# Order of the first filter taps' work in a sequence-kernel and LoRA block: tables by four heads, one load of t, moved angle steps

### What is the reference?

```python
dtA = (-jnp.exp(log_A_real) + 1j * A_imag) * dt[:, None]
Cs = Cc * (jnp.exp(dtA) - 1.0) / A
K = 2.0 * jnp.einsum('hn,hnl->hl', Cs, jnp.exp(dtA[:, :, None] * jnp.arange(512))).real
mask = jnp.arange(512) < length[:, None]
u_m = x * mask[:, None, :]
y = irfft(rfft(u_m, 1024) * rfft(K, 1024), 1024)[..., :512]
y = (y + u_m * D[:, None]) * mask[:, None, :]
ffn = y @ W_base.T + b_base
z = jnp.einsum('bth,erh->bter', y, lora_A[active])
contribs = jnp.einsum('bter,eor->bteo', z, lora_B[active]) * 2.0
alpha = softmax(log(prior[active] + 1e-12) + (y @ router_W.T + router_b)[..., active])
out = x + ffn + jnp.einsum('bteo,bte->bto', contribs, alpha)
```

### Which lines change?

The last steps of the tables of heads 0 to 7 are done for heads 0 to 3 and then for heads 4 to 7, and TensorE multiplies each group's tables when they are there. The taps of heads 0 to 3 are added up ahead of the fine table of heads 4 to 7 and of the mask. The tile t of head 0 comes as one load, not as two. The remainder of t of head 0 is taken after one step of the late fine angles, and the other three steps of these go to later places, two of them into steps 0 and 1. The late fine sines go from step 0 to step 1. ScalarE makes 13 of the late coarse angles (11 before) and GpSimd 11, and two pairs of them are placed around the split of t of head 1. Of the idle products of TensorE, 4 fewer stand ahead of the first convolution and 2 fewer in it.

```diff
@@ -18,14 +18,14 @@
 GH = P // COARSE
 G = H // GH
 BATCHES = ((0, 8), (8, H))
-MIDDLE = 19
+MIDDLE = 21
 ET, E, R = 16, 4, 8
 HALF = L // 2
 Z0, LG0 = HALF, HALF + E * R
 WIDE = L + E * R + E
 KB = HALF + E * R + E
 LORA_K = 3 * E * R + 2
-WARM_UP, FILL, EARLY = 8, 2, 10
+WARM_UP, EARLY = 4, 10
 FAR0 = 6
 KROW = P + L
 SCALING = 16.0 / 8.0
@@ -187,8 +187,7 @@
         k_done, k_ready = sem("k_done"), sem("k_ready")
         k_stored = [sem(f"k_stored{n}") for n in range(3)]
         coarse_ready, late_coarse_ready = sem("coarse_ready"), sem("late_coarse_ready")
-        first_block_loaded, first_block_hi, first_block_lo = (
-            sem("first_block_loaded"), sem("first_block_hi"), sem("first_block_lo"))
+        first_block_hi, first_block_lo = sem("first_block_hi"), sem("first_block_lo")
         pick_ready, picked, pick_used = sem("pick_ready"), sem("picked"), sem("pick_used")
         prior_ready, w_hi_ready, w_ready, mask_ready = (
             sem("prior_ready"), sem("w_hi_ready"), sem("w_ready"), sem("mask_ready"))
@@ -262,7 +261,6 @@
             sp.wait_ge(zeros_ready, 1)
             sp.dma_start(kpad[:, 0:P], zeros[:, :]).then_inc(zeros_stored, 16)
 
-            row = kpad[0:1, :]
             for g in range(2):
                 sp.wait_ge(k_ready, g + 1)
                 rows = kpad[g * GH:(g + 1) * GH, P:].rearrange("h (a b) -> h a b", b=FINE)
@@ -276,10 +274,7 @@
 
             sp.wait_ge(zeros_stored, 16)
             sp.wait_ge(k_stored[0], 16)
-            sp.dma_start(t_raw[:, 0, 0:P], bass.AP(row.tensor, row.offset + 1, [[1, P], [1, P]])).then_inc(
-                first_block_loaded, 16)
-            sp.dma_start(t_raw[:, 0, P:], bass.AP(row.tensor, row.offset + 1 + P, [[1, P], [1, L - P]])).then_inc(
-                t_loaded[0], 16)
+            load_t(0, 0)
             load_t(1, 1)
 
             def step(s, p, inner):
@@ -470,15 +465,16 @@
             act.wait_ge(picked, 2)
             A.activation(lora_b[0:3 * E * R, :], pick_ps[0:3 * E * R, :], ACT.Copy, scale=SCALING).then_inc(lora_b_hi, 1)
             A.activation(lora_b[LORA_K - 2:LORA_K, :], b_raw[LORA_K - 2:LORA_K, :], ACT.Copy).then_inc(lora_b_hi, 1)
-            coarse_angles(BATCHES[1][0], MIDDLE - 4)
+            coarse_angles(BATCHES[1][0], MIDDLE - 6)
             act.wait_ge(picked, 3)
             A.activation(w_hi[:, :, L:], pick_a_ps, ACT.Copy).then_inc(w_hi_ready, 1)
-            coarse_angles(MIDDLE - 4, MIDDLE)
-            act.wait_ge(first_block_loaded, 16)
+            coarse_angles(MIDDLE - 6, MIDDLE - 4)
+            act.wait_ge(t_loaded[0], 16)
             A.activation(t_hi[:, 0, 0:P], t_raw[:, 0, 0:P], ACT.Copy).then_inc(first_block_hi, 1)
-            act.wait_ge(t_loaded[0], 16)
             A.activation(t_hi[:, 0, P:], t_raw[:, 0, P:], ACT.Copy).then_inc(t_hi_ready, 1)
+            coarse_angles(MIDDLE - 4, MIDDLE - 2)
             split_t(1, 1, 16)
+            coarse_angles(MIDDLE - 2, MIDDLE)
 
             def step(s, p, inner):
                 q = 1 - p
@@ -521,9 +517,8 @@
                     if inner or s >= 2:
                         act.wait_ge(ffn_done, 2 * s - 2)
                     nc.scalar.activation(c_hi[:, p], conv_ps[:, p], ACT.Copy).then_inc(c_hi_ready, 1)
-                if not inner and s == 0:
+                if not inner and s == 1:
                     fine_sines(1)
-                if not inner and s == 1:
                     coarse_sines(1)
 
             steps(act, step, 0, H + 2)
@@ -704,22 +699,30 @@
 
             after(t_p)
             dve.wait_ge(sin_ready, 1)
-            t_f = did(fine_rotate(hs))
+            front, back = slice(0, GH), slice(GH, 2 * GH)
+            dve.wait_ge(d_loaded, 16)
+            dve.wait_ge(len_loaded, 16)
+            t_f = did(fine_rotate(front))
             dve.wait_ge(sin_ready, 2)
             dve.wait_ge(amp_c_ready, 1)
-            coarse_side(hs).then_inc(table_ready, 1)
+            coarse_side(front).then_inc(table_ready, 1)
             after(t_f)
-            t_f = did(fine_join(hs))
+            t_f = did(fine_join(front))
             after(t_f)
-            fine_side(hs).then_inc(table_ready, 1)
-            dve.wait_ge(len_loaded, 16)
+            fine_side(front).then_inc(table_ready, 1)
+            t_f = did(fine_rotate(back))
+            coarse_side(back).then_inc(table_ready, 1)
+            after(t_f)
+            t_f = did(fine_join(back))
+            dve.wait_ge(k_done, 1)
+            V.tensor_tensor(k_sb[:, 0], first_k_ps[0], d_lag0[:, 0], ALU.add).then_inc(k_ready, 1)
+            after(t_f)
+            fine_side(back).then_inc(table_ready, 1)
             V.tensor_tensor(mask[:, :, :], len_i[:, :].rearrange("p (o b) -> p o b", o=1).broadcast_to([P, J, B]),
                             const[:, C_STEP:C_STEP + J].rearrange("p (j o) -> p j o", o=1).broadcast_to([P, J, B]),
                             ALU.is_gt).then_inc(mask_ready, 1)
-            dve.wait_ge(d_loaded, 16)
-            for g in range(2):
-                dve.wait_ge(k_done, g + 1)
-                V.tensor_tensor(k_sb[:, g], first_k_ps[g], d_lag0[:, g], ALU.add).then_inc(k_ready, 1)
+            dve.wait_ge(k_done, 2)
+            V.tensor_tensor(k_sb[:, 1], first_k_ps[1], d_lag0[:, 1], ALU.add).then_inc(k_ready, 1)
             dve.wait_ge(u_hi_ready, 1)
             V.tensor_tensor(u_lo[:, 0], u_raw[:, 0], u_hi[:, 0].bitcast(f32), ALU.subtract).then_inc(u_lo_ready, 1)
 
@@ -733,14 +736,10 @@
             dve.wait_ge(first_block_hi, 1)
             V.tensor_tensor(t_lo[:, 0, 0:P], t_raw[:, 0, 0:P], t_hi[:, 0, 0:P].bitcast(f32), ALU.subtract).then_inc(first_block_lo, 1)
             t_f = did(fine_turns(late))
-            after(t_f)
-            t_f = did(fine_offset(late))
-            after(t_f)
-            t_f = did(fine_whole(late))
             dve.wait_ge(t_hi_ready, 1)
             V.tensor_tensor(t_lo[:, 0, P:], t_raw[:, 0, P:], t_hi[:, 0, P:].bitcast(f32), ALU.subtract).then_inc(t_lo_ready, 1)
             after(t_f)
-            fine_rest(late).then_inc(ang_ready, 1)
+            table_step = [did(fine_offset(late))]
 
             dve.wait_ge(mask_ready, 1)
             dve.wait_ge(bias_ready, 1)
@@ -804,8 +803,11 @@
                     if not inner and s == 0:
                         dve.wait_ge(t_hi_ready, 2)
                         V.tensor_tensor(t_lo[:, 1], t_raw[:, 1], t_hi[:, 1].bitcast(f32), ALU.subtract).then_inc(t_lo_ready, 1)
+                        after(table_step[0])
+                        table_step[0] = did(fine_whole(late))
                     if not inner and s == 1:
                         after(table_step[0])
+                        fine_rest(late).then_inc(ang_ready, 1)
                         coarse_rest(late).then_inc(ang_ready, 1)
                     if not inner and s == 2:
                         dve.wait_ge(sin_ready, 3)
@@ -834,7 +836,6 @@
                     after(table_step[0])
                     table_step[0] = did(fine_join(late))
 
-            table_step = [0]
             steps(dve, step, 0, H + 3)
 
 
@@ -865,8 +866,8 @@
             pe.wait_ge(warm_ready, 1)
             warm_up(EARLY)
 
-            pe.wait_ge(table_ready, 2)
             for g in range(2):
+                pe.wait_ge(table_ready, 2 * g + 2)
                 k_products(first_k_ps[g].rearrange("p (g b) -> p g b", g=1), g, g + 1)
 
 
@@ -890,7 +891,6 @@
                 part(t_hi, u_lo, 0, start=False, stop=False)
                 pe.wait_ge(first_block_lo, 1)
                 part(t_lo, u_hi, 0, start=False, stop=False)
-                warm_up(FILL)
                 pe.wait_ge(t_hi_ready, 1)
                 for d in range(1, J):
                     part(t_hi, u_hi, d, start=False, stop=False)
@@ -994,7 +994,7 @@
             for s in range(2, 2 * LOOP[0]):
                 step(s, s % 2, False)
                 if s == 4:
-                    pe.wait_ge(table_ready, 4)
+                    pe.wait_ge(table_ready, 6)
                     k_products(late_k_ps, 2, G)
             pe.wait_ge(k_ready, 3)
             steps(pe, step, 2 * LOOP[0], H + 2)
```

### What did one profiled run look like?

One profiled execution on the slowest core, in us unless ns is written; L12 is line 12 of the kernel. 1 busy time (PEld: TensorE's weight loads), 2 busy tenths in 40 slices (PEclk: granted clock), 3 DMA queues, 4 the chain that ended last, 5 costly groups with the idle time before them and its releaser, 6 DMA issues.

```text
span 196.8 us, 4605 instructions
## 1 busy us (share of the span) xinstructions
PE 183.9 (93%) x1336; PEld 174.1 (88%) x1336; DVE 140.9 (72%) x417; ACT 98.4 (50%) x293; POOL 94.0 (48%) x97
## 2 busy tenths in 40 slices
PE   0499899899999999999999999999999999999992
PEld 0368789799999999999999999999999999999981
DVE  4999997877566766667777666676666666667753
ACT  2779467455436544444445555445545544444330
POOL 5549474955244544555555555444444444555000
PEclk9999999999999999999999999999999999999999
DMA  3810484484288767675666566666666665643332
GB/s 112 308 82 14 151 263 114 127 258 153 68 270 281 242 193 218 179 219 170 219 189 199 187 213 205 194 190 202 213 213 213 207 208 184 217 145 107 108 110 107
DMA packets 21093, 35.68 MB, mean 181 GB/s; under 512 B 3498, under 2 KB 4554, under 8 KB 20956
## 3 DMA queue, kind: packets, MB, share of 16 engines
q1 hardware_dynamic: 21084, 35.57, 57.9%
HBM read 27.09 MB, written 8.47 MB: 181 GB/s over the span
## 4 chain that ended last, share of the span: by engine, by line
PE 76%; DVE 17%; ACT 2%; issue 2%; DMA 1%; DVEq 0%
PE ffn_ps L931 45%; PE conv_ps L917 23%; PE ffn_ps L950 4%; DVE w_lo L730 2%; PE zt_ps L941 2%; PE pick_ps L912 2%; DVE conv_ps L802 1%; DVE ang_c L594 1%; DMA modes<-modes_in 1%; DVE o_sb L762 1%; DVE ex_q L564 1%; ACT L498 1%; DVE sin_f L691 1%; DVE sin_f L688 1%; ACT c_hi L523 1%
## 5 line engine op out<-in xcount | busy, mean ns | idle before, releaser
L931 PE MATMUL ffn_ps<-w_hi,c_hi 128*128 128x256 f32 (+1 forms) x256 | 78.4, 306 | 0.7 <-DVE o_sb L762 0.7
L387 POOL TENSOR_TENSOR u_split<-u_raw,u_split 128x512 fp32r<-128x512 f32 x31 | 41.0, 1322 | 75.2 <-ACT u_split L440 75.2
L931 PE MATMUL ffn_ps<-w_hi,c_lo 128*128 128x256 f32 (+1 forms) x256 | 74.0, 289 | 0.0
L931 PE MATMUL ffn_ps<-w_lo,c_hi 128*128 128x256 f32 (+1 forms) x256 | 73.8, 288 | 0.0
L931 PEld LDWEIGHTS ffn_ps<-w_hi,c_hi 128*128 128x128 f32 x256 | 48.1, 188 | 1.2 <-issue 1.0
L931 PEld LDWEIGHTS ffn_ps<-w_lo,c_hi 128*128 128x128 f32 x256 | 48.4, 189 | 0.0
L931 PEld LDWEIGHTS ffn_ps<-w_hi,c_lo 128*128 128x128 f32 x256 | 48.2, 188 | 0.0
L823 DVE TENSOR_TENSOR c_lo<-conv_ps,c_hi 128x512 fp32r<-128x512 f32 x32 | 22.1, 691 | 29.4 <-ACT c_hi L523 29.4
L391 POOL TENSOR_TENSOR t_lo<-t_raw,t_hi 128x512 fp32r<-128x512 f32 x30 | 40.0, 1335 | 0.6 <-ACT t_hi L444 0.6
L917 PE MATMUL conv_ps<-u_split,t_hi 128*128 128x512 f32 (+2 forms) x196 | 38.9, 335 | 0.0
L917 PEld LDWEIGHTS conv_ps<-u_split,t_hi 128*128 128x128 f32 x196 | 31.8, 189 | 2.8
(11 more groups left out here) (140 smaller groups left out, 205.9 us busy)
## 6 DMA issues: line engine op xcount, KB each, us to landing
u_raw<-u_in SPq DMA_DIRECT2D x32, 256.0 KB, 3.4
x_sb<-x_in SPq DMA_DIRECT2D x32, 256.0 KB, 3.0
t_raw<-kpad SPq DMA_DIRECT2D x31, 256.0 KB, 3.7
out<-o_sb SPq DMA_DIRECT2D x31, 256.0 KB, 2.1
w_raw<-wt_in SPq DMA_DIRECT2D x1, 1024.0 KB, 5.5
lb<-lb_in SPq DMA_DIRECT2D x1, 256.0 KB
la<-la_in SPq DMA_DIRECT2D x1, 256.0 KB
out<-o_sb SPq DMA_DIRECT2D x2, 128.0 KB, 1.8
```

The costliest lines, as they stand in the source:

```text
L387: P_.tensor_tensor(u_lo[:, p], u_raw[:, p], u_hi[:, p].bitcast(f32), ALU.subtract).then_inc(u_lo_ready, 1)
L931: mm = nc.tensor.matmul(ffn_ps[:, p, bank, 0:cols.stop - cols.start], cc[:, p, j * P:(j + 1) * P], w[:, j, cols], start=(n == 0 and j == 0 ...
```

### What were the times without the change?

| | |
|---|---|
| median of 3 runs | 198.62 us (198.56 to 200.98) |
| the profiled execution's own time | 198.56 us |
| its span | 196.8 us |
| PE (TensorE) busy | 183.9 us, 93% |
| DVE (VectorE) busy | 140.9 us, 72% |
| ACT (ScalarE) busy | 98.4 us, 50% |
| POOL (GpSimd) busy | 94.0 us, 48% |
| chain that ended last | PE 76%, DVE 17%, ACT 2%, issue 2% |

### What was predicted before the run?

VectorE was taken to bound the kernel up to 37.9 us, TensorE after. Table operations (+0.3 us) and less overlap (-0.4 to -0.7 us) gave -0.1 to -0.4 us, taken as -0.3 us: 198.3 us, range 197.5 to 199.1 us.

### What happened to the run time?

The kernel now needs 1.2% more time.

The changed kernel took 201.59 us, the median of 19 executions (199.56 to 202.97), against 198.63 us before (198.18 to 200.98, 19 executions). The ratio of the compared executions is 1.0121 with a 95% interval of 1.0096 to 1.0145: slower by about 1.2%, clear of noise, within 2%. The quotient of the two medians is 1.0149. The two differ because the executions of the changed kernel lie in two groups, with the median in the slower one: 15 with a mean granted clock of 0.972 to 0.981 took 201.32 to 202.97 us (middle 201.66), and 4 with a mean clock of 0.998 to 1.000 took 199.56 to 200.22 us (middle 199.72). The profiled execution is one of the first group; it took 201.83 us, its span is 200.0 us.

What follows compares the result with a forecast made beforehand.

Steps and rivals of the forecast that it cites:

- VectorE's chain to the output tile of head 0: Up to 37.9 us, late angles to output tile at 37.17 us: said to bind; TensorE sets the end from there.
- The stall of 0.56 us for the remainder of t: TensorE at 23.69 us, head 0: remainder about 1 us earlier, first convolution 0.5 to 1 us earlier, mostly given back.
- Four more table operations: VectorE's chain: halved operations cost about 0.6 us more, less some 0.3 us idle ahead of the first taps: +0.3 us.
- The rest of the late coarse angles: VectorE, 1.72 us beside GpSimd's split from 28.53 us: half or more of the overlap goes, -0.4 to -0.7 us.
- The strongest way to the other side: Moved angle steps meet GpSimd's earlier work: four extra operations plus one 0.8 us stretch, 199.5 us; no separate chance given.

### Why was the prediction wrong?

The forecast was 198.3 us, from 197.5 to 199.1 us; the kernel took 201.59 us. Two steps of it failed. Its sum had no term for TensorE's clock, and the clock cost about 1.9 us. And it took the overlap of VectorE's late angles with GpSimd as going away, where it moved on to other steps, and that cost 1.1 to 1.4 us. Each was isolated:

1. **TensorE's clock, about 1.9 us, in 15 of 19 executions.** These took 201.66 us in the middle, the four at a full clock 199.72 us. The trace shows the clock at 0.50 from about 17.8 to 24.6 us. What brings it down are the table steps by four heads: with them alone in the kernel before, it was down in 6 of 10 executions; with them undone in the changed kernel, it was full in 8 of 8; with three idle products around the two groups of table products, in 10 of 10.
2. **The moved angle steps, 1.1 to 1.4 us, in every execution.** With TensorE's clock held full by these three idle products, the changed kernel took 200.02 us against 198.64 us (1.38 us more); its own four executions at a full clock stood 1.09 us over the kernel before (199.72 against 198.63 us). With the fine angle steps and their sines put back besides, it took 198.44 us against 198.49 us.

The two don't simply add up: 1.9 and 1.4 us are 3.3 us, and the medians are 3.0 us apart. In the trace with the clock lost the moved rest of the fine angles took 1.44 us, not 2.08 us as with the clock full. There the mask product behind the first convolution starts 1.55 us later than before (26.00 against 24.45 us), and from it to the output tile of head 0 it takes 1.68 us longer (14.40 against 12.72 us). With the clock full it starts 0.70 us earlier (23.75 us), and the way to the tile is 2.30 us longer (15.02 us).

Point by point:

- *Up to 37.9 us VectorE's chain to the output tile of head 0 binds, and only what moves that tile counts.* Right about the point: the tile came 3.2 us later and the span grew by 3.2 us. With the clock at 0.50, however, six idle products (2.86 us) and the first convolution (2.50 us) of TensorE were in that chain, which the forecast did not foresee.
- *The stall of 0.56 us for the remainder of t goes, and is mostly given back as a wait for VectorE.* Right with the clock full: the first convolution had no such wait, and its mask product started 0.70 us earlier. The remainder of t passes two angle steps, though, not three as the forecast has it; the third stood behind it already. And it took 1.19 us instead of 0.55 us, because it now started behind GpSimd's late decays. With the angle steps put back the first convolution waited 0.99 us, and the kernel was 1.4 us faster: the stall had cost nothing.
- *Four more table operations cost 0.3 us net.* Not seen in the time: with the tables by four heads alone, the executions at a full clock took 198.33 to 199.13 us, against 198.64 us. The split of the weights on VectorE did start 0.31 us later (16.38 against 16.07 us) in the changed kernel, but took 4.09 us instead of 4.71 us, and so ended 0.31 us earlier (20.47 against 20.78 us). GpSimd started its late decays 0.74 us later there (15.79 against 15.05 us); that this is why is not shown. What this part did cost, TensorE's clock, was missing from the sum: the forecast put it at nothing without a reason. It read the clock of 1.00 in the kernel before as given, and did not ask what kept it there.
- *The rest of the late coarse angles loses its overlap with GpSimd, 0.4 to 0.7 us won.* The term itself came, even larger: 1.80 us fell to 0.95 us. But the overlap did not go, it changed its victim. With the late fine sines moved from step 0 to step 1, ScalarE takes up u of head 2 at 24.98 us (clock full) instead of 26.41 us, so that GpSimd's split ran beside the rounding of the coarse angles (0.55 to 1.40 us), and its split of t beside the moved rest of the fine angles (0.95 to 2.08 us). That is 1.98 us lost for 0.85 us won; with the 0.54 us for which VectorE then idled ahead of the mask product it makes 1.67 us, and the output tile came 1.6 us later (38.77 against 37.17 us). The forecast also named the wrong neighbour: what held up the coarse rest before was GpSimd's split of u, which began at 27.18 us. The split of t at 28.53 us came behind the coarse rest and was itself drawn out, from 1.3 to 1.92 us.
- *The strongest way to the other side: the moved steps meet GpSimd's earlier work and stretch by 0.8 us, 199.5 us.* That mechanism is what happened, priced for one stretched step where there were two and, with the remainder of t, a third. Its 0.3 and 0.8 us on 198.6 us also make 199.7 us, not 199.5 us. With GpSimd's two splits of head 2 cut to 16 of 512 columns the time fell by 1.97 us. It should have been the main case: the forecast had moved both GpSimd's splits and VectorE's steps in time, and checked only one step against them. Even so it would have missed the measured time, which needs the clock too.

What the overlap costs is told by who comes first. In the kernel before, the rest of the coarse angles, 27.49 to 29.29 us, began 0.31 us behind a split of GpSimd that ended at 28.47 us; the rest of the fine angles, begun at 23.56 us and ahead of GpSimd's operation at 23.72 us, took its 0.95 us unhindered, and GpSimd's took 1.54 us. The same amounts come back in every trace. A VectorE step of 0.55 us that started behind a GpSimd operation ended 0.41 or 0.42 us after it (nine cases), one of 0.95 us 0.80 to 0.82 us after it (seven cases), wherever in it it had started. GpSimd's split of t, 1.3 us alone, ended 1.15 to 1.17 us after the VectorE step that it started behind (five cases). The mask product, which reads PSUM, took 0.69 us at 29.61 us in the middle of GpSimd's split of t (29.24 to 30.85 us), as it does elsewhere. The Trainium skill, page "SBUF — State Buffer", section "SBUF: two separate sides", says that VectorE and GpSimd share a pair of SBUF ports as an exclusive lock, for a VectorE operation in a two-port mode or with two inputs in SBUF against a GpSimd one that reads SBUF; whoever starts first holds it for the whole instruction while the other is blocked. The traces agree, in both directions.

### What carries over to other kernels?

When steps on one engine are moved to close a stall, lay the other engine's timeline beside the new places, for every moved step and every step that gets a new neighbour, and ask which of two starts first: here a stall of 0.56 us that bound nothing was traded for 1.98 us of stretched steps in the binding chain, against 0.85 us won there. When a producer is cut into smaller pieces, look at what this does to TensorE's stream; the clock can be lost a few microseconds later. A few idle products around the pieces kept it in 33 of 34 executions here (four kernels that had them; the exception had a mean clock of 0.983). If executions of one kernel fall in two groups, compare their mean clocks before reading one trace.

### What did the runs show of the hardware that was not expected?

The same kernel loses the clock in some executions and keeps it in others: the kernel with the tables by four heads alone kept it in 4 of 10, in one of them with TensorE busy only 1.46 us of the 2 us from 14 us; the changed kernel kept it in 4 of 19, and the trace of one that lost it shows 1.57 us there. The length of a pause does not tell it: with the tables in one batch TensorE waited 1.67 us ahead of the first convolution, and the clock stayed at 1.00. What does tell it stays open. Once lost it stayed at 0.50 for almost 7 us although TensorE was busy 2.00 us of every 2 us from 18 to 24 us. VectorE and GpSimd don't slow each other by a share, they queue: the rounding of 0.55 us ended 0.41 us after a GpSimd split that had started 0.29 us ahead of it, and took 1.40 us. So 0.29 us of order decided over 0.85 us.
